# A routed-expert tower on one core: one scattered row for both choices, merged layer-norm scales, residual by a ratio, another order of the step

## Chip, cores, metric

One Trainium2 chip, one core. The metric is the time of one execution on the device in microseconds (us); lower is better.

## What is computed

128 sequences of 128 tokens, 128 features. Three parts follow one another; only the third matters here. `h` comes from a token embedding with three taps and a gated attention layer. Then:

```python
x1 = layernorm(x, ln1_g, ln1_b)              # x is layernorm(h), without scale and shift
q, k, v = x1 @ wq, x1 @ wk, x1 @ wv          # 8 heads of 16
p = softmax(q k^T * dh ** -0.5)
x = x + (p v) @ wo
x2 = layernorm(x, ln2_g, ln2_b)
probs = softmax(x2 @ wr)                     # 64 experts
gate_v, gate_i = top_k(probs, 2)             # gates normalised to sum 1
pos = rank of the token within its expert; keep = pos < 1024
buf[expert, pos] = x2
y = gelu(buf @ w1 + b1) @ w2 + b2
x = x + sum over the two choices of y * gate
return h + x
```

## The kernel before

**Stages.** Constants; a front block, in which the embedding and gated attention (`embedding`) and then the attention and routing (`front`) run as software pipelines over 32 groups of four sequences (512 tokens), the last four steps of the first overlapping the first of the second; `phase3`, the 64 experts; `phase4`, the weighted sum. All of `h` stays in SBUF (`s.h`).

**The attention and routing steps.** There is no planner: each engine has its own queue, written out by hand as `body(i)` for step i, and counting semaphores tie them (`wait_ge`; `after` is the same wait, left out while its value is not positive). In step i a queue works on several groups: statistics of group i (VectorE, `stats`, L965 and L969); their scales (GpSimd, L610 to L620); normalised input `n` and the copy `nn` of the first normalisation alone, which is the residual (ScalarE, L918, L939, group i-1); q, k, v (i-2); scores, row maximum, and the maximum's transpose (i-3); turned scores, exponential, weighted values (i-3 and i-4); output projection and residual sum `xa` (L774, L1049, i-5), statistics and scales of the second normalisation (L628 to L635) and the addition into `s.h` (L640); normalised rows (L892), the transpose of x2 (L810), the router's logits (i-6); top two, ranks, slots (VectorE, L1026 to L1079) and the scatter (i-7).

A group is treated in two halves (pairs of sequences), h = 0 and 1. One score bank `p_s` (four PSUM banks wide) carries, in turn, the scores (L687), which VectorE reduces to row maxima (`maxes`, L987), and the turned scores (L702), which ScalarE exponentiates (`exps`, L859); twice in a step. A second bank, `p_m`, carries the transposed maxima (`turn_max`, L712), read by `lower` (L995), and the transposed outputs (`turn_out`, L737), read by `normalise` (L1005, L1007), also twice. `b_x` serves q, k, v and the transpose of n; `b_y` the attention transpose, the output projection, x2 and the logits. The orders of the queues before:

- TensorE: scores(0), transpose of n, transpose of att, weigh(0), turned_scores(1), turn_max(0), output projection, q, turn_out(0), scores(1), ranks (L792, L796), k, x2, turned_scores(0), weigh(1), turn_max(1), v, logits (L829), turn_out(1).
- ScalarE: xt, att_t, unload(0), rows (L892), exps(1), q, kp, x2t, n, exps(0), unload(1), v, logits, nn.
- VectorE: maxes(0), top two, lower(0), index and one-hot (L1037, L1040), xa, normalise(0), statistics in, maxes(1), ranks and slots (L1062 to L1079), statistics out, lower(1), normalise(1).
- GpSimd: copy of the rows and payload (L600, L601), scales in, scales out, sum into `s.h`, eight scatters (L648, one for each sequence and choice).
- SP: zeroes `back` in 16 transfers while the steps run (L543).

A scale is a chain on GpSimd: variance plus eps, negated mean, a power with exponent -0.5 (L616, eight columns: both roots of the two nested normalisations; L632, four columns), and a product. A row in DRAM has 132 numbers: 128 features and, in column 128, the row of `back` to which the expert's output goes (2 x token + choice, an integer). Because that number differs between the two choices, each row exists twice in SBUF (`rows[b][:, t, choice, :]`).

**The experts.** For each expert the queues branch on its token count (`by_count`, L1174 to L1183): the first tile of 128 rows always; up to 256 tokens one more; up to 512 three more (FEW); above that three and four. Tokens are transposed (L1226, L1270), scaled (L1333, L1351), multiplied (L1238, L1264), passed through gelu (L1300, L1308), multiplied again (L1247, L1275), biased (L1342, L1356) and sent by index (L1380). L1336 and L1353 copy the index out of the rows.

Of the kernel before, what the change touches and what calls it, by code (L numbers as in the profile page):

```python
# [16 lines left out]
I32 = mybir.dt.int32  # L17
# [5 lines left out]
P = 128  # L23
# [18 lines left out]
NOWHERE = 1 << 24  # L42

# [21 lines left out]
def constants(nc, ctx, s, ins):  # L65
# [8 lines left out]
    s.expo = sb("expo", [P, 2 * G])  # L74
# [4 lines left out]
    with nc.Block() as block:  # L79
# [6 lines left out]
        def _(pool):  # L86
# [5 lines left out]
            pool.wait_ge(const_ready, 3)  # L92


def embedding(nc, s, ins, ctx, held):
# [84 lines left out]
    def gpsimd(pool):  # L180
# [5 lines left out]
        def body(i):  # L186
# [3 lines left out]
            if on(2):  # L190
# [12 lines left out]
                                        ve[:].rearrange("p a t -> p (a t)"), s.expo[:],  # L203
# [123 lines left out]
    def vector(dve):  # L327
# [3 lines left out]
        V.memset(zrow[:, :, P:P + 1].bitcast(I32), NOWHERE).then_inc(zero_made, 1)  # L331
# [87 lines left out]
def front(nc, s, ins, held):  # L419
# [21 lines left out]
    mv = several("mv", [P, G, 2])  # L441
    ve = sb("ve", [P, 2, G])
    nm = sb("nm", [P, G])
    rs = several("rs", [P, 4, G])
    n = several("n", [P, G, P])
    nn = several("nn", [P, G, P], count=4)
# [9 lines left out]
    with ExitStack() as place:  # L456
        zeros = sb("zeros", [P, BACK_PART])
        iota_e = sb("iota_e", [P, E], I32)
        iota_f = sb("iota_f", [P, E])
        payload = sb("payload", [P, SEQS, 2], I32)  # L460
# [12 lines left out]
        mv2 = several("mv2", [P, G, 2])  # L473
        ve2 = sb("ve2", [P, G])
        nm2 = sb("nm2", [P, G])
        rs2 = several("rs2", [P, 2, G])
        rows = several("rows", [P, G, 2, ROW], count=4)
# [22 lines left out]
        n_done, nn_done, nt_ps, xt_done = sem("n"), sem("nn"), sem("nt_ps"), sem("xt")  # L500
# [4 lines left out]
        bn2_done, mv2_done, ve2_done, pow2_done, rs2_done = (sem(x) for x in ("bn2", "mv2", "ve2", "pow2", "rs2"))  # L505
        n2_done, rows_done, x2_ps, x2_done, lg_ps, lg_done = (
            sem(x) for x in ("n2", "rows", "x2_ps", "x2", "lg_ps", "lg"))
# [8 lines left out]
        EARLY, MADE = 3, 15  # L516
# [3 lines left out]
        M_EVEN, M_ODD, ONE_EVEN, ONE_ODD = range(4)  # L520

# [4 lines left out]
        with nc.Block() as block:  # L526
# [20 lines left out]
            def _(pool):  # L547
# [14 lines left out]
                def late_constants():  # L562
# [6 lines left out]
                    make(nc_g.iota(iota_e[:], pattern=[[1, E]], base=0, channel_multiplier=0))  # L569
                    make(nc_g.iota(payload[:].rearrange("p s k -> p (s k)"), pattern=[[2 * P, SEQS], [1, 2]], base=0,  # L570
# [7 lines left out]
                    make(nc_g.tensor_copy(iota_f[:], iota_e[:]))  # L578
# [4 lines left out]
                def body(i):  # L583
# [7 lines left out]
                    r, c6, d6 = i - 6, (ph - 6) % 2, (ph - 6) % 4  # L591
# [5 lines left out]
                    if on(6):  # L597
# [62 lines left out]
            def _(pe):  # L660
                embed = emb.tensor(pe)

                def body(i):
# [65 lines left out]
                    def turn_out(h):  # L729
                        pair = 2 * x + h  # L730
                        pe.wait_ge(u_done, pair + 1)
                        if on(3):
                            pe.wait_ge(qa_done, pair + 3)
                        else:
                            after(pe, att_done, pair)
# [793 lines left out]
```

## Time and profile before

| | |
|---|---|
| runs, median of 3 | 1440.96 us (1440.32 to 1444.12) |
| profiled execution | 1433.21 us, its span 1431.4 us |
| embedding stage | about 0 to 340 us |
| attention and routing | about 340 to 963 us |
| experts | about 970 to 1350 us |
| weighted sum | about 1357 to 1431 us |
| busy over the span | TensorE 1140.8 (80%), VectorE 896.0 (63%), ScalarE 857.7 (60%), GpSimd 899.2 (63%) |
| TensorE clock granted | 0.945 of full over the span; full through nearly all of the attention steps |

The profile is of one execution, on one core. Busy time leaves out waits, branches and the issuing of DMAs. A row of the view in order of time has start, duration, engine, line, operation, output<-input; in square brackets how long the engine was idle before it and who ended that. PE is the matmul side of TensorE, PEld its weight loads, DVE VectorE, ACT ScalarE, POOL GpSimd. "issue" means that the profile shows nobody for whom the engine waited. Ends of matmuls are modelled.

### The profile page before, as it was taken

How to read it: one execution, taken by the hardware profiler on the slowest of the kernel's cores; microseconds unless marked ns; L12 is line 12 of the kernel's file. 1: busy time of each engine (PE TensorE's matmuls, PEld its weight loads, DVE VectorE, ACT ScalarE, POOL GpSimd, SP SyncE). 2: the span in 40 equal slices, each digit the busy share in tenths (PEclk: the TensorE clock that was granted, in tenths of full speed). 3: DMA queues.
4: the chain of work that ended last, by engine and by line, in shares of the span. 5: the costliest groups of instructions: out<-in, count | busy, mean ns of one | idle time of the engine just before them, and what ended most of it. 6: DMA issues, size and time to landing. Idle time of an engine off the chain costs nothing. (4 is left out here: it accounts for less than half of the span.)

```text
span 1431.4 us, 36087 instructions
## 1 busy us (share of the span) xinstructions
PE 1140.8 (80%) x11349; PEld 916.0 (64%) x11350; DVE 896.0 (63%) x2612; ACT 857.7 (60%) x1738; POOL 899.2 (63%) x1188
## 2 busy tenths in 40 slices
PE   0999999997889898888888888516898898888500
PEld 0688888875577676666666667415677787777400
DVE  2888888885578888888888878621222222223187
ACT  1777777775788777777777776303344434334265
POOL 6888888733348888887878887873253444443433
PEclk9999999999999999999999999758999999999855
DMA  7988888841001111111111111103525544435299
GB/s 208 279 254 266 259 263 265 251 130 67 2 35 62 65 71 54 52 45 44 40 42 39 38 40 42 37 10 90 181 83 190 183 151 144 154 99 186 74 363 328
DMA packets 112474, 185.56 MB, mean 130 GB/s; under 512 B 17287, under 2 KB 80310, under 8 KB 110256
## 3 DMA queue, kind: packets, MB, share of 16 engines
q1 hardware_dynamic: 87952, 134.75, 27.9%
q0 software_dynamic: 24352, 48.72, 11.4%
q8 instruction: 84, 1.38, 0.4%
q14 instruction: 86, 0.70, 0.2%
HBM read 92.00 MB, written 87.88 MB: 126 GB/s over the span
## 5 line engine op out<-in xcount | busy, mean ns | idle before, releaser
L648 POOL DMA_INDIRECT slots<-b_rows,b_sidx x256 | 259.5, 1014 | 75.5 <-issue 73.3
L1380 POOL DMA_INDIRECT back<-c_yl,c_dl x101 | 98.2, 972 | 158.3 <-DVE c_yl L1342 133.6
L214 POOL DMA_INDIRECT a_emb<-in_table,a_ids x128 | 145.9, 1140 | 41.5 <-issue 36.6
L1308 ACT ACTIVATE c_ht<-c_ph,c_b 128x128 f32<-128x128 f32 x256 | 73.0, 368 | 163.9 <-PE c_ph L1264 163.9
L987 DVE TENSOR_REDUCE b_mxp<-b_s 128x16 f32<-128x2048 f32 x64 | 146.7, 2293 | 19.7 <-PE b_s L687 18.6
L859 ACT ACTIVATE b_et<-b_s 128x2048 f32<-128x2048 f32 x64 | 119.2, 1862 | 4.3 <-PE b_s L702 4.3
L1300 ACT ACTIVATE c_htl<-c_ph,c_b 128x384 f32<-128x384 f32 (+2 forms) x132 | 75.8, 587 | 55.8 <-PE c_ph L1238 50.7
L1238 PE MATMUL c_ph<-c_xtl,w 128*128 128x384 f32 (+2 forms) x264 | 92.7, 502 | 14.8 <-DVE c_xtl L1333 14.8
L1380 POOL DMA_INDIRECT back<-c_y,c_d x64 | 62.1, 971 | 58.7 <-DVE c_y L1356 43.4
L702 PE MATMUL b_s<-b_qa,b_kp 32*128 32x128 f32 x2048 | 75.1, 283 | 29.7 <-DVE b_mxp L987 27.5
L905 ACT ACTIVATE b_kp<-b_x,b_side 128x512 f32<-128x512 f32 x64 | 46.3, 773 | 81.1 <-PE b_x L803 81.1
L702 PEld LDWEIGHTS b_s<-b_qa,b_kp 32*128 32x128 f32 x2048 | 62.9, 186 | 47.6 <-DVE b_mxp L987 47.4
L687 PE MATMUL b_s<-b_kp,b_q 32*128 32x256 f32 x1024 | 73.3, 400 | 18.2 <-ACT b_et L859 18.1
L1264 PE MATMUL c_ph<-c_xt,w 128*128 128x128 f32 x512 | 72.8, 287 | 15.0 <-issue 12.1
L1351 DVE TENSOR_SCALAR c_xt<-c_px,vec 128x128 f32<-128x128 f32 x64 | 26.2, 410 | 92.0 <-PE c_px L1270 92.0
L1238 PEld LDWEIGHTS c_ph<-c_xtl,w 128*128 128x128 f32 x264 | 46.3, 191 | 53.0 <-DVE c_xtl L1333 19.9
L1264 PEld LDWEIGHTS c_ph<-c_xt,w 128*128 128x128 f32 x512 | 64.6, 198 | 18.6 <-issue 16.3
L270 PEld LDWEIGHTS a_bank<-a_wo,a_vg 128*128 128x128 f32 x512 | 62.1, 192 | 15.9 <-issue 14.3
L892 ACT ACTIVATE b_rows<-b_xa,b_rs 128x128 f32<-128x128 f32 x128 | 52.8, 484 | 31.7 <-POOL b_rs L635 31.7
L1275 PE MATMUL c_py<-w,c_ht 128*128 128x128 f32 x512 | 69.7, 280 | 1.7 <-issue 1.7
L724 PE MATMUL b_v<-b_et,b_vone 128*32 128x128 f32 x2048 | 69.2, 276 | 0.3 <-DVE b_base L1066 0.3
L1247 PE MATMUL c_pyl<-w,c_htl 128*128 128x128 f32 x520 | 63.1, 279 | 6.3 <-ACT c_htl L1300 6.3
(171 smaller groups left out, 3145.7 us busy)
## 6 DMA issues: line engine op xcount, KB each, us to landing
w<-in_w SPq DMA_DIRECT2D x64, 576.0 KB
slots<-a_zrow SPq DMA_DIRECT2D x64, 528.0 KB
back<-b_zeros SPq DMA_DIRECT2D x16, 1024.0 KB
d_got<-back SPq DMA_DIRECT2D x32, 512.0 KB, 5.7
out<-d_res POOLq DMA_DIRECT2D x32, 256.0 KB, 5.4
a_prev<-a_emb SPq DMA_DIRECT2D x32, 224.0 KB
a_next<-a_emb SPq DMA_DIRECT2D x32, 224.0 KB
c_x<-slots SPq DMA_DIRECT2D x64, 66.0 KB
```

Of the source, the lines that this page charges most:

```text
L214: nc.gpsimd.indirect_dma_start(emb[e % AHEAD][:, t, :], None, ins["table"], bass.IndirectOffsetOnAxis(ap=ids[:, e * G + t:e * G + t + 1], ...
L648: nc_g.indirect_dma_start(ins["slots"], bass.IndirectOffsetOnAxis(ap=sidx[:, 2 * (z * G + t) + kk:2 * (z * G + t) + kk + 1], axis=0), rows ...
L687: last = nc.tensor.matmul(p_s[:, pair_cols(r4, half)], q[c][lane4, t * P:(t + 1) * P], kp[c][lane4, :, t * P:(t + 1) * P], start=True, sto ...
L702: last = nc.tensor.matmul(p_s[:, at:at + P], kp[buf][lane4, eo, t * P:(t + 1) * P], qa[h][lane4, 2 * half + eo, :], start=True, stop=True)
L859: nc.scalar.activation(et[h][:].rearrange("p a k n -> p (a k n)"), p_s[:], ACT.Exp).then_inc(ex_done, 1)
L987: V.tensor_reduce(mxp[:, 16:16 + 4 * P].rearrange("p (k r z) -> p r k z", k=4, z=32)[:, :, :, 0], p_s[:].rearrange("p (r k j) -> p r k j", ...
L1238: nc.tensor.matmul(p_h[ch][:, 0:n * P], w12[b1_][:, ch * P:(ch + 1) * P], xtl[:, first * P:(first + n) * P], start=True, stop=True).then_i ...
L1264: last = nc.tensor.matmul(p_h[b1_ % 2][:, ch * P:(ch + 1) * P], w12[b1_][:, ch * P:(ch + 1) * P], xt0[:], start=True, stop=True)
L1275: last = nc.tensor.matmul(p_y[:, 0:P], ht0[b2_ % 2][:, ch, :], w12[b2_][:, FF + ch * P:FF + (ch + 1) * P], start=(ch == 0), stop=(ch == FC ...
L1300: nc.scalar.activation(htl[:, ch, first * P:(first + n) * P], p_h[ch][:, 0:n * P], ACT.Gelu_apprx_tanh, bias=b1[:, bass.ds(e * FC + ch, 1) ...
L1308: nc.scalar.activation(ht0[b % 2][:, ch, :], p_h[b % 2][:, ch * P:(ch + 1) * P], ACT.Gelu_apprx_tanh, bias=b1[:, bass.ds(e * FC + ch, 1)]) ...
L1380: nc.gpsimd.indirect_dma_start(ins["back"], bass.IndirectOffsetOnAxis(ap=index, axis=0), rows, None, bounds_check=2 * TOKENS - 1, oob_is_e ...
```

## The change

1. The row has two more fields as floats: TOKEN (column 128, 2 x token) and CHOICE (column 129, the index of the first choice). Each token has one row in SBUF, and both scatters send it. The copies on GpSimd go; ScalarE writes the two fields. In the experts VectorE works out the index: token + (choice is not this expert).
2. The scales of the group that enters and of the one that leaves are made by one chain on GpSimd, one power of up to twelve columns for eight and four. Two small products are new: `root` and `ratio`.
3. `nn` goes. The residual is n times `ratio`, added in the residual sum: four `scalar_tensor_tensor` operations in place of one `tensor_tensor`.
4. Another order of the step on TensorE, ScalarE and VectorE; turn_out(1) and normalise(1) of a group move into the next step.
5. In the experts the middle case is two tiles wide up to 384 tokens; above 384 it is three and four.

```diff
-        rows = several("rows", [P, G, 2, ROW], count=4)
+        rows = several("rows", [P, G, ROW], count=4)
...
-                    if on(6):
-                        pool.wait_ge(n2_done, r + 1)
-                        nc_g.tensor_copy(rows[d6][:, :, 1, 0:P], rows[d6][:, :, 0, 0:P]).then_inc(rows_done, 1)
-                        nc_g.tensor_copy(rows[d6][:, :, :, P:P + 1].bitcast(I32).rearrange("p t k a -> p t (k a)"),
-                                         payload[:, bass.ds(r * G, G), :]).then_inc(rows_done, 1)
+                    if on(0) or on(5):
+                        lo, hi = (OUT if on(5) else IN), (IN if on(0) else OUT)
+                        if on(0):
+                            pool.wait_ge(mv_done, G * i + G)
+                        if on(5):
+                            pool.wait_ge(mv2_done, G * f + G)
+                        after(pool, rs_done, i)
+                        after(pool, ratio_done, min(i, GROUPS))
+                        after(pool, n_done, min(i - 1, GROUPS))
+                        after(pool, n2_done, i - 6)
+                        nc_g.tensor_scalar(ve[:, lo:hi + 1, :], mv[b][:, lo:hi + 1, :, 1], EPS, None, ALU.add).then_inc(ve_done, 1)
+                        if on(0):
+                            nc_g.tensor_scalar(ve[:, R_IN, :], mv[b][:, IN, :, 1], 1.0 + EPS, EPS * EPS,
+                                               ALU.mult, ALU.add).then_inc(ve_done, 1)
+                        nc_g.tensor_scalar(nm[:, lo:hi + 1, :], mv[b][:, lo:hi + 1, :, 0], -1.0, None, ALU.mult).then_inc(ve_done, 1)
+                        nc_g.tensor_tensor(rs[b][:, cols, :].rearrange("p a t -> p (a t)"), ve[:, cols, :].rearrange("p a t -> p (a t)"),
+                                           s.expo[:, 0:(top_col + 1 - lo) * G], ALU.pow).then_inc(pow_done, 1)
+                        if on(0):
+                            nc_g.tensor_tensor(root[:], ve[:, R_IN, :], rs[b][:, R_IN, :], ALU.mult).then_inc(root_done, 1)
+                        nc_g.tensor_tensor(rs[b][:, B_OUT + lo:B_OUT + hi + 1, :], nm[:, lo:hi + 1, :],
+                                           rs[b][:, R_OUT + 2 * lo:R_OUT + 2 * hi + 1:2, :], ALU.mult).then_inc(rs_done, 1)
+                        if on(0):
+                            nc_g.tensor_tensor(ratio[i % 6][:], rs[b][:, R_ONE, :], root[:], ALU.mult).then_inc(ratio_done, 1)
...
                         pool.wait_ge(slot_done, z + 1)
-                        pool.wait_ge(rows_done, 2 * z + 2)
+                        pool.wait_ge(n2_done, z + 1)
+                        pool.wait_ge(token_done, z + 1)
+                        pool.wait_ge(choice_done, z + 1)
...
-                                    rows[d7][:, t, kk, :], None, bounds_check=SLOTS - 1,
+                                    rows[d7][:, t, :], None, bounds_check=SLOTS - 1,
...
+                        nc.scalar.copy(rows[d6][:, :, TOKEN], payload[:, r * G:(r + 1) * G]).then_inc(token_done, 1)
...
+                    if on(7):
+                        act.wait_ge(ixf_done, o + 1)
+                        nc.scalar.copy(rows[d7][:, :, CHOICE], ixf[:, :, 0]).then_inc(choice_done, 1)
...
-                        V.tensor_tensor(xa[e][:], b_y[:].rearrange("p (t n) -> p t n", t=G), nn[(ph - 5) % 4][:],
-                                        ALU.add).then_inc(xa_done, 1)
+                        for t in range(G):
+                            last = V.scalar_tensor_tensor(xa[e][:, t, :], n[f % 5][:, t, :], ratio[f % 6][:, t:t + 1],
+                                                          b_y[:, t * P:(t + 1) * P], ALU.mult, ALU.add)
+                        last.then_inc(xa_done, 1)
...
-                    with eng.If_cmp(count, (FIRST + FEW) * P, "IS_GT"):
+                    with eng.If_cmp(count, (FIRST + TWO) * P, "IS_GT"):
                         work(((0, FEW), (FEW, MORE)))
                     with eng.Else():
-                        work(((0, FEW),))
+                        work(((0, TWO),))
...
-                        nc.vector.tensor_copy(d0[:, bass.ds(i, 1)], x0[ph][:, P:P + 1].bitcast(I32)).then_inc(d0_done, 1)
+                        nc.vector.scalar_tensor_tensor(d0[:, bass.ds(i, 1)], x0[ph][:, CHOICE:CHOICE + 1],
+                                                       s.experts[:, bass.ds(i, 1)], x0[ph][:, TOKEN:TOKEN + 1],
+                                                       ALU.not_equal, ALU.add).then_inc(d0_done, 1)
```

The orders after the change (the moved pieces are the same code):

- TensorE: scores(0), weigh(0), transpose of n, turn_out(1) of group i-5, turned_scores(1), turn_max(0), q, transpose of att, scores(1), k, output projection, turn_out(0), ranks, turned_scores(0), turn_max(1), v, x2, weigh(1), logits.
- ScalarE: xt, unload(0), exps(1), q, att_t, rows, token, kp, choice, n, exps(0), x2t, unload(1), v, logits.
- VectorE: maxes(0), normalise(1) of group i-5, top two, statistics in, lower(0), index and one-hot, maxes(1), xa, normalise(0), statistics out, ranks and slots, lower(1).
- GpSimd: merged scales, sum into `s.h`, eight scatters.

`turn_max` of half h waits for `att_done` of the pair two before it, which `normalise` gives; that wait is unchanged.

## Rows read from the trace of the kernel before

**Rows 1.** One steady step: length, busy PE, PEld, DVE, ACT, POOL, clock, DMA, GB/s.
```profile
598.91:616.82 17.91, 15.74 (x234) 12.33 (x230) 14.73 (x48) 14.01 (x26) 14.48 (x21) 1.00 0.20 74
```

**Rows 2.** GpSimd in order of time: start us, us, instruction, idle time before.
```profile
614.97 0.63 POOL L600 COPY b_rows<-b_rows 128x512 f32<-128x512 f32 x1
...
615.82 0.24 POOL L610 TENSOR_SCALAR b_ve<-b_mv 128x4 f32<-128x4 f32 x1
...
616.82 1.67 POOL L616 TENSOR_TENSOR b_rs<-b_ve,expo 128x8 f32<-128x8 f32 x1 [0.18 <-POOL b_nm L613]
...
618.96 0.23 POOL L628 TENSOR_SCALAR b_ve<-b_mv 128x4 f32<-128x4 f32 x1
...
619.68 1.04 POOL L632 TENSOR_TENSOR b_rs<-b_ve,expo 128x4 f32<-128x4 f32 x1 [0.18 <-POOL b_nm L629]
...
621.05 1.27 POOL L640 TENSOR_TENSOR h_all<-b_xa,h_all 128x512 f32<-128x512 f32 x1
```

**Rows 3.** The power of the first scales: all 32, and one start.
```profile
L616 POOL TENSOR_TENSOR b_rs<-b_ve,expo x32: 1665/1674/1677, 322.0 to 849.2; 128x8 f32<-128x8 f32 x32
...
438.50 1.68 POOL L616 TENSOR_TENSOR b_rs<-b_ve,expo 128x8 f32<-128x8 f32 x1 [0.18 <-POOL b_nm L613]
```

**Rows 4.** Waits from 436 to 865 us: in total us, times, longest.
```profile
POOL slots L648 <- issue: 54.5, 187, 1.2
...
ACT b_rows L892 <- POOL b_rs L635: 18.4, 20, 1.5
```

**Rows 5.** GpSimd in order of time, wind-down of the stage.
```profile
881.90 0.24 POOL L628 TENSOR_SCALAR b_ve<-b_mv 128x4 f32<-128x4 f32 x1 [1.61 <-DVE b_mv L969]
...
961.81 0.97 POOL L648 DMA_INDIRECT slots<-b_rows,b_sidx  x1 [0.30 <-issue]
```

**Rows 6.** Residual sum and its kin: groups (xcount | busy us, mean ns), pieces.
```profile
L1457 DVE SCALAR_TENSOR_TENSOR d_part<-d_got,gates,h_all 128x128 f32<-128x128 f32 x128 | 36.6, 346 | 17.3 <-DMA d_got<-back 16.3 <-issue 0.3
...
L1049 DVE TENSOR_TENSOR b_xa<-b_y,b_nn 128x512 f32<-128x512 f32 x32 | 21.9, 684 | 2.2 <-ACT b_rows L892 1.7 <-PE b_y L774 0.4
...
1362.91 1.06 DVE d_part L1457 x4
...
616.28 1.67 ACT L939 ACTIVATE b_nn<-h_all,b_rs 128x128 f32<-128x128 f32 x4
```

**Rows 7.** Steady steps in order of time: the users of the score bank.
```profile
606.05 0.26 DVE L1005 RECIPROCAL b_rd<-b_m 128x16 f32<-128x16 f32 x1
...
606.34 0.42 DVE L1007 TENSOR_TENSOR b_att<-b_m,b_rd 128x256 f32<-128x256 f32 x1
...
609.58 0.60 PE L810 MATMUL b_y<-ident,b_rows 128*128 128x128 f32 x4
...
611.54 1.08 PE L724 MATMUL b_v<-b_et,b_vone 128*32 128x128 f32 x32
...
613.94 1.00 PE L829 MATMUL b_y<-b_wr,b_x2t 128*128 128x64 f32 x8
...
617.50 2.29 DVE L987 TENSOR_REDUCE b_mxp<-b_s 128x16 f32<-128x2048 f32 x1 [0.39 <-PE b_s L687]
...
619.85 1.17 PE L702 MATMUL b_s<-b_qa,b_kp 32*128 32x128 f32 x32 [0.38 <-DVE b_mxp L987]
...
622.69 1.85 ACT L859 ACTIVATE b_et<-b_s 128x2048 f32<-128x2048 f32 x1
...
624.68 1.15 PE L687 MATMUL b_s<-b_kp,b_q 32*128 32x256 f32 x16 [0.88 <-ACT b_et L859]
```

**Rows 8.** A middle expert in order of time; the copy of the index.
```profile
1117.65 2.85 PE L1238 MATMUL c_ph<-c_xtl,w 128*128 128x384 f32 x8 [1.04 <-DVE c_xtl L1333]
...
1121.27 2.94 PE L1247 MATMUL c_pyl<-w,c_htl 128*128 128x128 f32 x24 [0.76 <-ACT c_htl L1300]
...
1123.94 0.97 PEld L1264 LDWEIGHTS c_ph<-c_xt,w 128*128 128x128 f32 x8
...
L1353 DVE COPY c_d<-c_x 128x1 int32 x60 | 8.6, 144 | 0.1
```

More of the change, by code:

```diff
@@ L440, in front @@
     bn = sb("bn", [P, G, 6])
[L441 to L446, printed above, removed]
+    mv = several("mv", [P, 2, G, 2])
+    ve = sb("ve", [P, 3, G])
+    rs = several("rs", [P, 5, G])
+    nm = sb("nm", [P, 2, G])
+    root = sb("root", [P, G])
+    ratio = several("ratio", [P, G], count=6)
+    n = several("n", [P, G, P], count=5)
     xt = sb("xt", [P, N])
@@ L826, in body @@
                     if on(6):
+                        pe.wait_ge(n2_done, r + 1)
+                        if on(5):
+                            pe.wait_ge(xa_done, f + 1)
+                        after(pe, lg_done, r)
+                        for t in range(G):
+                            last = nc.tensor.transpose(b_y[:, t * P:(t + 1) * P], rows[d6][:, t, 0:P], s.ident[:])
+                        last.then_inc(x2_ps, 1)
+                    if on(4):
+                        if on(7):
+                            pe.wait_ge(cb_done, 2 * o + 2)
+                        weigh(1)
+                    if on(6):
                         pe.wait_ge(x2_done, r + 1)
@@ L901, in body @@
                         nc.scalar.activation(q[b][:], b_x[:], ACT.Copy, scale=float(DH) ** -0.5).then_inc(q_done, 1)
+                    if on(5):
+                        act.wait_ge(at_ps, f + 1)
+                        after(act, wo_ps, f)
+                        nc.scalar.copy(att_t[:], b_y[:]).then_inc(at_done, 1)
+                    if on(6):
+                        act.wait_ge(rs_done, r + 6)
+                        if on(10):
+                            act.wait_ge(scattered[d6], (quad + (ph - 6) // 4) * (16 * SCATTERS))
+                        for t in range(G):
+                            last = nc.scalar.activation(rows[d6][:, t, 0:P], xa[c6][:, t, :], ACT.Identity,
+                                                        bias=rs[a][:, B_OUT, t:t + 1], scale=rs[a][:, R_OUT, t:t + 1])
+                        last.then_inc(n2_done, 1)
+                        nc.scalar.copy(rows[d6][:, :, TOKEN], payload[:, r * G:(r + 1) * G]).then_inc(token_done, 1)
+                    if on(2):
                         act.wait_ge(k_ps, g + 1)
@@ L1021, in body @@
                         maxes(0)
+                    if on(5):
+                        normalise(f, 1)
                     if on(7):
```

228 lines of the change are left out of this document (89 added, 139 removed).

## The prediction

> **What bounds the kernel now.** I read the page first, to split the span: the embedding stage, the attention and routing stage (over 40% of the span), the experts, the final sum. The change touches the second in every step and the third in its middle case. Then I read one steady step of the second stage by engine [rows 1]. No engine is full by busy time: the columns show TensorE 15.74 of 17.91 us, VectorE 14.73, ScalarE 14.01, GpSimd 14.48, at full granted clock. Busy time does not name the bound, so next come GpSimd's instructions in order of time [rows 2]. There the reader should see that each instruction begins when its predecessor ends: up to 0.2 us inside the chain of powers, about 0.3 us ahead of each of the eight scatters, and this idle time is put down to "issue", not to another engine: 54.5 us over 187 scatters [rows 4]. Who waits for whom says the same from the other side: ScalarE waited 18.4 us in 20 steps for the scales that GpSimd makes [rows 4]. GpSimd's queue sets the step. Its length is (849.2 - 438.50) / 23 = 17.86 us, from the first full interval to the last [rows 3]; the intervals in which the same queue carries scales and scatters together number 25.
>
> **What the change takes from GpSimd.** (a) The copy of the row for the second expert and of the payload, L600 and L601, go: from 614.97 to 615.82 is 0.85 us [rows 2]. The number of scatters and their bytes stay, since each row is still sent twice. (b) Two chains of scales become one. Now L610 to L640 takes 621.05 - 615.82 = 5.23 us [rows 2]. Afterwards: the three small operations 1.00 (615.82 to 616.82; a few more elements each, which I cost at nothing); the power and the product behind it, 618.96 - 616.82 = 2.14, with twelve columns for eight in the power, so 0.63 more (1.67 against 1.04 for four columns fewer); then two new products, root and ratio, at 0.29 each, which is what the power and product leave after the power (2.14 - 1.67 - 0.18). Sum 1.00 + 2.14 + 0.63 + 0.58 = 4.35, saved 0.88. If the power cost nothing for more columns it would be 1.51, if it cost a whole second call (1.21 with its wait) 0.30. Together 1.73 us, and a GpSimd step of 16.13.
>
> **What is next.** A stall that goes is worth only the distance to the next bound, so I lay out the new order by hand. The score bank has one copy and four users per half step. After the change the longest ring that I find is: first row maximum 2.29, turned scores 1.17, exponential 1.85, second scores 1.15, second maximum 2.29 [rows 7]; then the residual sum and normalise(0) on VectorE; then turn_max(1), which needs normalise(0) of the same bank, and behind it on TensorE's queue v, x2, weigh(1), the logits, and the next scores 1.15. Normalise is 0.26 + 0.42 [rows 7]. The TensorE block without x2 ran from 611.54 to 614.94 = 3.40 in the old order, x2 adds 0.60 [rows 7]. The residual sum is the open price: one addition of 512 elements at 0.68 becomes four operations of 128 with a scalar from memory and one input in PSUM. The same operation on SBUF is 0.346 alone, but four in a row took 1.06 [rows 6]. I take 1.06; the ends are 0.68 (no more than the addition) and 4 x 0.346 = 1.38. The Trainium skill, page "VectorE: DVE Perf Modes", section "The TRN2 errata", holds that such operations pay a fixed extra latency per instruction, which a single large tile pays once and many small tiles pay each; taken at its word that is the 1.38 end, where the four in a row show 1.06. The ring: 8.75 + 1.06 + 0.68 + 3.40 + 0.60 + 1.15 = 15.64, and six hand-overs between engines at 0.06 (617.50 + 2.29 to 619.85 [rows 7]) make 16.0. So this ring and GpSimd's queue end within 0.13 us of each other. Two bounds that close to each other never mesh perfectly, so I take 16.3 us a step.
>
> **What hides the rest.** ScalarE loses the second normalised copy, L939, 1.67 us a step [rows 6], and gains two tiny copies (token, choice), at most a quarter of that each: about 13.2 us of work, hidden in 16.3. VectorE goes from 14.73 to 15.1 [rows 1, 6]: also hidden, but with 1.2 us left it is the thinnest cover; if that fails the step grows one for one. The moved steps issue the same matmuls. turn_out(1) and normalise(1) slip into the next step: they add to the latency of a group, not to the rate, and scores(0) and weigh(0) run ahead of them. The new waits of the scatters (row, token, choice) stand behind scales and the sum on GpSimd, whose queue then holds eight scatters; what they wait for is made at least a ScalarE pass earlier. The two constants made at the start lie beside the first load. The zeroing and its DMAs do not change. SP's queue is passed by no moved step.
>
> **Sum for this stage.** 25 x (17.86 - 16.3) = 39 us. In the wind-down the queue of GpSimd is again full after one wait of 1.61 us at 881.90, and its last scatter starts at 961.81 [rows 5]; four copies of 0.85 fall out of that stretch: 3.4 us. The steps before the first scatter are not full on GpSimd; I count nothing there, and up to 4 us in the range because ScalarE has less to do.
>
> **Experts.** The middle case is that of 257 to 512 tokens, three tiles wide now. Counting the routing of the reference on its inputs finds four such experts, with 352, 372, 374 and 375 tokens, all at most 384, so all four become two wide and none moves up to seven. One such expert holds TensorE from 1117.65 to 1123.94 [rows 8]. A third of the 24 second matmuls goes, a third of the 2.67 us from 1121.27 on: 0.9. The first part of 3.62 us shrinks by something between nothing and a third (1.2); I take 0.8, and 0.1 for a transpose. 1.8 x 4 = 7 us, with 4 to 9 in the range. The index is now computed instead of copied (0.144 a piece [rows 8]); at worst 0.346; 64 experts and 33 later units make 0.2 x 97 = 19 us if nothing hid it, but TensorE does not wait for it and the send is queued on an engine with gaps in this stage: nothing.
>
> **Total.** 39 + 3 + 7 = 49 us. Against the profiled execution, 1433.2 (span 1431.4 plus 1.8 around it), that is 1384; the median of the runs shown is 1441.0, 7.8 higher than the profiled one, so as a median 1392.
>
> **Rivals.**
> - The ring is longer than I drew it. ScalarE's end to TensorE's start is 0.14, not 0.06 (622.69 + 1.85 to 624.68 [rows 7]); the four residual operations may cost their full 1.38; and the exponential, which in the old order started 1.67 us after its scores were there (619.85 + 1.17 to 622.69) because ScalarE was at other work, may keep a quarter of that: 15.64 + 0.32 + 6 x 0.14 + 0.4 = 17.2 us. Then 25 x 0.66 + 3 + 7 = 27 and 1414. For it: VectorE would hold 15.4 of 17.2 and every step has such small gaps. Against it: the new order puts nothing but two short ScalarE operations ahead of that exponential. Chance 0.2.
> - No gain in the steps. By busy time VectorE is ahead of GpSimd in the step (14.73 against 14.48 [rows 1]) and the change gives it 0.38 more. If it were the bound, 25 x 0.38 = 9.5 would be lost and 7 + 3 won: 1441. Against it speak its waits in the step, 3.2 us, and GpSimd's none. Chance 0.04. (The Trainium skill, "Perfetto Trace Analysis", section "Identifying the Most-Contended Engine", says that the engine of highest occupancy is the one to optimise first, and its occupancy reading is this rival; the waits here contradict it.)
> - Slower. ScalarE now waits in the middle of its step for the index of the first choice, and behind that wait are queued the normalised input and the exponential of the next half, without which the next scores cannot start. VectorE makes the index after the routing maxima and the statistics. It decides when the step passes 17.86 + (3 + 7 + 4.3) / 25 = 18.4, that is, once that index comes 2.1 us later than a step of 16.3 has room for. At 2.6 the step is 18.9 and the time 1441 + 26 - 10 = 1457. For it: by order alone the index may stand as late as 11 us into VectorE's 15.1 (2.29 + 1.06 + 0.68 lie behind it). Against it: it stands ahead of the second maximum, and in the old trace VectorE is at most one short wait behind. Chance 0.04.
> - The routing counts differ from mine, and middle experts go up to seven tiles instead of down to two: each would add about 4/3 of its 6.3 us, 8 us; four of them 34, which leaves 39 + 3 - 34 = 8 us, 1433. Chance 0.01.
> The forecast keeps 0.71, of which 0.1 is for more than 55 us saved.
>
> **Numbers.** Own range of the forecast: step 16.1 with 9 for the experts and 4 early, 44 + 3 + 9 + 4 = 60, 1381; step 16.8, 27 + 3 + 4 = 34, 1407. With the next rival the range is 1377 to 1416. A measurement of this kernel tells about 0.3%, 4.3 us, from no change. Faster: 0.71 + 0.2 + 0.01, less a little for the unknown, 0.91; same 0.05; slower 0.04.
>
> **What would show it.** Steady steps from one long power to the next at 16.3 (16.1 to 16.8); a power of 2.3 us; GpSimd still without waits for others or with waits under 0.3; the residual group near 1.06; VectorE near 93% busy in the step. Wrong would be: TensorE waiting at turn_max(1) for normalise(0) by more than 1 us, GpSimd waiting for the statistics each step (the ring rules), ScalarE waiting ahead of the choice copy, or an expert stage that is not 4 to 9 us shorter.

## The result, and the profile after

The changed kernel takes 1381.62 us (median of 4 runs, 1381.43 to 1385.74) where the kernel before takes 1442.43 (4 runs, 1440.32 to 1444.12): a ratio of 0.9592, 95% interval 0.9566 to 0.9617, 60.8 us less. The forecast was 1392, 49 less, with a range of 1377 to 1416. The profiled execution after is 1381.74 us long (span 1380.0), at the median; the one of before was 1433.21 (span 1431.4), 9 us under it. So the two traces account for 51.4 us only, and the rest needs the last experiment.

One steady step, by engine (length, busy PE, PEld, DVE, ACT, POOL, clock, DMA, GB/s), against [rows 1]:

```profile
614.04:630.16 16.12, 15.53 (x238) 12.41 (x230) 14.61 (x51) 12.70 (x23) 13.14 (x16) 1.00 0.23 81
```

The step is 16.12 us for 17.91. TensorE's work is what it was (15.53 against 15.74), but its busy time now fills 96% of the step. The same in GpSimd's view, in order of time, and all powers of the run in one row, against [rows 2, 3]:

```profile
420.42 2.30 POOL L621 TENSOR_TENSOR b_rs<-b_ve,expo 128x12 f32<-128x12 f32 x1 [0.18 <-POOL b_nm L616]
...
435.34 0.70 POOL L614 TENSOR_SCALAR b_ve<-b_mv 128x4 f32<-128x4 f32 x1
436.12 0.24 POOL L616 TENSOR_SCALAR b_nm<-b_mv 128x8 f32<-128x8 f32 x1
436.54 2.30 POOL L621 TENSOR_TENSOR b_rs<-b_ve,expo 128x12 f32<-128x12 f32 x1 [0.18 <-POOL b_nm L616]
...
614.04 2.30 POOL L621 TENSOR_TENSOR b_rs<-b_ve,expo 128x12 f32<-128x12 f32 x1 [0.18 <-POOL b_nm L616]
...
617.05 1.26 POOL L637 TENSOR_TENSOR h_all<-b_xa,h_all 128x512 f32<-128x512 f32 x1
618.48 1.10 POOL L647 DMA_INDIRECT slots<-b_rows,b_sidx  x1 [0.17 <-issue]
...
628.63 0.25 POOL L612 TENSOR_SCALAR b_ve<-b_mv 128x8 f32<-128x8 f32 x1
628.96 0.70 POOL L614 TENSOR_SCALAR b_ve<-b_mv 128x4 f32<-128x4 f32 x1
629.74 0.24 POOL L616 TENSOR_SCALAR b_nm<-b_mv 128x8 f32<-128x8 f32 x1
630.16 2.30 POOL L621 TENSOR_TENSOR b_rs<-b_ve,expo 128x12 f32<-128x12 f32 x1 [0.18 <-POOL b_nm L616]
...
807.79 2.30 POOL L621 TENSOR_TENSOR b_rs<-b_ve,expo 128x12 f32<-128x12 f32 x1 [0.18 <-POOL b_nm L616]
```
```profile
L621 POOL TENSOR_TENSOR b_rs<-b_ve,expo x37: 1041/2302/2332, 321.9 to 884.0; 128x12 f32<-128x12 f32 x27, 128x8 f32<-128x8 f32 x5, 128x4 f32<-128x4 f32 x5
```

The power of twelve columns takes 2.30, as forecast. From the power at 436.54 to the one at 807.79 lie 23 steps, as between 438.50 and 849.2 before [rows 3]: 16.14 us each. One chain takes 1.53 up to the power (628.63 to 630.16) and 3.01 from there on (read one step earlier, 614.04 to 617.05), 4.54 in all against 5.23 before.

The waits from 436 to 824 us (total, times, longest), against [rows 4]:

```profile
ACT b_xt L878 <- PE b_x L757: 55.3, 24, 2.3
POOL slots L647 <- issue: 55.0, 188, 1.3
DVE b_mxp L984 <- PE b_s L686: 31.2, 25, 1.3
ACT b_et L858 <- PE b_s L701: 18.4, 24, 0.8
...
PE b_s L701 <- DVE b_mxp L984: 9.1, 24, 0.4
```
```profile
PE b_s L686 <- ACT b_et L858: 4.9, 24, 0.2
```
```profile
POOL b_ve L612 <- issue: 1.2, 5, 0.3
```

ScalarE's wait for GpSimd's scales, 18.4 in 20 steps before, is gone. ScalarE and VectorE now wait for TensorE. GpSimd still hardly waits at the head of its chain (1.2 us in all). So busy time and waits both point to TensorE, with GpSimd right behind it. In order of time, the step has two halves of different kinds:

```profile
615.36 1.15 PE L686 MATMUL b_s<-b_kp,b_q 32*128 32x256 f32 x16
...
616.58 2.29 DVE L984 TENSOR_REDUCE b_mxp<-b_s 128x16 f32<-128x2048 f32 x1 [1.27 <-PE b_s L686]
...
618.92 1.17 PE L701 MATMUL b_s<-b_qa,b_kp 32*128 32x128 f32 x32 [0.38 <-DVE b_mxp L984]
...
620.16 1.88 ACT L858 ACTIVATE b_et<-b_s 128x2048 f32<-128x2048 f32 x1 [0.77 <-PE b_s L701]
...
622.18 1.15 PE L686 MATMUL b_s<-b_kp,b_q 32*128 32x256 f32 x16 [0.21 <-ACT b_et L858]
...
623.39 2.29 DVE L984 TENSOR_REDUCE b_mxp<-b_s 128x16 f32<-128x2048 f32 x1
...
625.60 1.11 DVE L1057 SCALAR_TENSOR_TENSOR b_xa<-b_n,b_ratio,b_y 128x128 f32<-128x128 f32 x4
...
626.42 1.17 PE L701 MATMUL b_s<-b_qa,b_kp 32*128 32x128 f32 x32
...
626.91 0.42 DVE L1004 TENSOR_TENSOR b_att<-b_m,b_rd 128x256 f32<-128x256 f32 x1
...
627.52 0.66 PE L711 MATMUL b_m<-ident,b_mxp 128*128 128x128 f32 x4
...
627.69 1.88 ACT L858 ACTIVATE b_et<-b_s 128x2048 f32<-128x2048 f32 x1
...
629.54 0.78 ACT L927 ACTIVATE b_x2t<-b_y,vec 128x512 f32<-128x512 f32 x1
...
630.45 0.97 PEld L829 LDWEIGHTS b_y<-b_wr,b_x2t 128*128 128x128 f32 x8 [0.20 <-ACT b_x2t L927]
...
631.48 1.15 PE L686 MATMUL b_s<-b_kp,b_q 32*128 32x256 f32 x16
```

From 615.36 to 622.18 the score bank goes round: scores, maxima, turned scores, exponential, scores; TensorE idles twice (0.38, 0.21). That is 6.82 us. From 622.18 to 631.48, 9.30 us, TensorE runs twelve pieces of work (with that second scores) with one gap of 0.20 ahead of the logits. normalise(0) ends at 627.33, 0.19 ahead of turn_max(1).

The gap ahead of the logits is a wait for ScalarE, and it stands in every step:

```profile
PEld b_y L829 <- ACT b_x2t L927: 4.8, 24, 0.2
```

ScalarE starts the second exponential (627.69) as soon as the turned scores are there (626.42 + 1.17) and the normalised input has been written, makes `x2t` right behind it (629.54), and only then can the logits start. So up to the second turned scores the order of TensorE's queue sets the pace; behind them the way through ScalarE ends 0.2 us after TensorE's own work.

The wind-down and a middle expert, against [rows 5, 8]:

```profile
916.40 0.97 POOL L647 DMA_INDIRECT slots<-b_rows,b_sidx  x1 [0.30 <-issue]
```
```profile
1074.38 1.99 PE L1240 MATMUL c_ph<-c_xtl,w 128*128 128x256 f32 x8 [1.02 <-DVE c_xtl L1335]
1077.03 2.05 PE L1249 MATMUL c_pyl<-w,c_htl 128*128 128x128 f32 x16 [0.66 <-ACT c_htl L1302]
1078.92 1.06 PE L1266 MATMUL c_ph<-c_xt,w 128*128 128x128 f32 x8
```

Where the 51.4 us of the two traces lie (for before: 438.50, 849.2, 961.81, 1431.4). The forecast's 39 us stood for 25 steps of 1.56 us; 23 of them are the steady ones, one lies ahead of them and one behind:

| part | before | after | saved | forecast |
|---|---|---|---|---|
| up to the power of the first full step | 438.5 | 436.5 | 2.0 | 1.6 |
| 23 steady steps | 410.7 | 371.3 | 39.4 | 35.9 |
| from there to the last scatter | 112.6 | 108.6 | 4.0 | 5.0 |
| last scatter to the end | 469.6 | 463.6 | 6.0 | 7 |

### The profile page after: what moved, and what is told of

Same layout as the page of the kernel before. It is cut to its first block and busy times, and to the rows that moved or that the text cites. A ratio compares the mean times of both kernels' runs of the same rounds, so it can differ in the third digit from the quotient of the medians.

```text
span 1380.0 us, 35920 instructions
## 1 busy us (share of the span) xinstructions
PE 1136.7 (82%) x11313; PEld 921.5 (67%) x11314; DVE 896.9 (65%) x2708; ACT 816.0 (59%) x1674; POOL 859.5 (62%) x1077
## 5 line engine op out<-in xcount | busy, mean ns | idle before, releaser
L647 POOL DMA_INDIRECT slots<-b_rows,b_sidx x256 | 255.0, 996 | 75.9 <-issue 74.7
L1384 POOL DMA_INDIRECT back<-c_yl,c_dl x97 | 94.3, 973 | 155.3 <-DVE c_yl L1344 131.4
L1302 ACT ACTIVATE c_htl<-c_ph,c_b 128x384 f32<-128x384 f32 (+3 forms) x132 | 73.6, 574 | 55.2 <-PE c_ph L1240 53.1
L1240 PE MATMUL c_ph<-c_xtl,w 128*128 128x384 f32 (+3 forms) x264 | 91.5, 498 | 14.2 <-DVE c_xtl L1335 13.5
L621 POOL TENSOR_TENSOR b_rs<-b_ve,expo 128x12 f32<-128x12 f32 (+2 forms) x37 | 75.7, 2047 | 6.8 <-POOL b_nm L616 6.8
L1266 PEld LDWEIGHTS c_ph<-c_xt,w 128*128 128x128 f32 x512 | 64.8, 198 | 18.4 <-issue 14.3
L1344 DVE TENSOR_TENSOR c_yl<-c_py,w 128x384 f32<-128x384 f32 x12 | 6.7, 558 | 99.8 <-PE c_py L1249 99.8
L878 ACT ACTIVATE b_xt<-b_x,vec 128x512 f32<-128x512 f32 x32 | 24.9, 777 | 75.8 <-PE b_x L757 74.1
```

The costliest lines, as they stand in the source:

```text
L621: nc_g.tensor_tensor(rs[b][:, cols, :].rearrange("p a t -> p (a t)"), ve[:, cols, :].rearrange("p a t -> p (a t)"), s.expo[:, 0:(top_col + ...
L647: nc_g.indirect_dma_start(ins["slots"], bass.IndirectOffsetOnAxis(ap=sidx[:, 2 * (z * G + t) + kk:2 * (z * G + t) + kk + 1], axis=0), rows ...
L1240: nc.tensor.matmul(p_h[ch][:, 0:n * P], w12[b1_][:, ch * P:(ch + 1) * P], xtl[:, first * P:(first + n) * P], start=True, stop=True).then_i ...
L1266: last = nc.tensor.matmul(p_h[b1_ % 2][:, ch * P:(ch + 1) * P], w12[b1_][:, ch * P:(ch + 1) * P], xt0[:], start=True, stop=True)
L1302: nc.scalar.activation(htl[:, ch, first * P:(first + n) * P], p_h[ch][:, 0:n * P], ACT.Gelu_apprx_tanh, bias=b1[:, bass.ds(e * FC + ch, 1) ...
L1384: nc.gpsimd.indirect_dma_start(ins["back"], bass.IndirectOffsetOnAxis(ap=index, axis=0), rows, None, bounds_check=2 * TOKENS - 1, oob_is_e ...
```

## The experiments

Ratios are to the kernel before on the same chip in the same session (median 1443.66 us for e1 to e4, 1437.02 for e5 to e8, 1441.12 for e9 to e12), so ratios can be compared across sessions and times less well; the change itself has 0.9592. "Step" is the mean of 23 steps between the powers in the profiled execution, as above. It repeats: 17.86 in both executions of the kernel before, 16.14 in the change and in e4, which leaves the steps as they are.

### The two parts alone: work and order

**e1_old_no_second_row.** The old kernel without the copy of the features into the second choice's row, which is left out (the payload is still copied). It tests whether GpSimd's queue set the old step.

```diff
-                        nc_g.tensor_copy(rows[d6][:, :, 1, 0:P], rows[d6][:, :, 0, 0:P]).then_inc(rows_done, 1)
...
-                        pool.wait_ge(rows_done, 2 * z + 2)
+                        pool.wait_ge(rows_done, z + 1)
```

> The kernel before, without the copy of the features into the second choice's row (L600, 0.65 us of GpSimd a step, 32 times); the second rows stay zero, so the second choices' values are left out. If GpSimd's queue sets the old step, each step with a full queue shortens by the whole copy: period 17.86 to 17.2, some 30 steps, 18 to 20 us less. Rival (the old order of the other engines sets the step, GpSimd only looks full): no change, within 4 us.

1427.78 us, ratio 0.9889 (0.9853 to 0.9925). Step 17.19 for 17.86: 0.67 less for an operation of 0.63 to 0.66. GpSimd's queue did set the old step.

**e3_new_work_old_order.** All of the change but the order of the step: one row, merged scales, residual by ratio, two tiles, in the old orders of TensorE, ScalarE and VectorE.

> The changed kernel with the old order of TensorE, ScalarE and VectorE. If GpSimd alone sets both steps, the period is 16.1 as in the changed kernel and the time 1382. My theory is that the old order has a floor of its own above that: its steps ahead of the first scatter already take 16.0 without any routing work. Then the period is 16.6 to 17.6 and the time 13 to 38 us above the changed kernel. Rival (order worth nothing): 1382 within 4.

1412.14 us, ratio 0.9783 (0.9747 to 0.9818). Step 17.13. GpSimd now waits, and TensorE waits for the row maxima:

```profile
PEld b_s L701 <- DVE b_mxp L982: 49.0, 47, 1.7
...
POOL b_ve L612 <- issue: 38.0, 24, 2.0
PE b_s L701 <- DVE b_mxp L982: 37.2, 47, 1.4
```

**e2_old_work_new_order.** The old work (two rows, two chains of scales, `nn`) in the new order.

> The kernel before with the new order of TensorE, ScalarE and VectorE alone; two chains of scales, both copies of the row and the second normalised input stay. If GpSimd's queue sets the old step, the period stays 17.86 and the time within 4 us of before (before the first scatter up to 4 us may be won). Rival (order sets it): most of the 60 us is won here, period near 16.2.

1437.22 us, ratio 0.9966 (0.9942 to 0.9989). Step 18.05. The time is 5 us shorter all the same, mainly because the first full step comes 6.6 us earlier (power at 431.89 for 438.50). ScalarE waits for GpSimd's scales more than twice as much as before:

```profile
POOL slots L648 <- issue: 52.3, 179, 1.2
ACT b_rows L899 <- POOL b_rs L635: 39.9, 19, 2.8
```

The four steps side by side:

| | old work on GpSimd | new work |
|---|---|---|
| old order | 17.86 | 17.13 |
| new order | 18.05 | 16.14 |

Work alone is worth 0.73 us a step, order alone costs 0.19, both together give 1.72. The old order has a floor of its own at 17.13, only 0.7 below the 17.86 that GpSimd set: in e3 GpSimd has the whole relief and stands waiting 38.0 us in 24 steps at the head of its chain. (That floor is measured with the new work in it, the longer residual sum too; with the old work it is at most the 17.19 of e1.) The new order is worth 1 us a step, but only once GpSimd is out of its way. Most of e2's 0.19 lies in GpSimd's own queue: its L628 has a mean of 0.46 us for 0.23 before, because in about half of the steps it falls on an operation of VectorE, an effect that the last section takes up.

### What sets the new step

**e7_new_one_add.** The ratio is left out: one addition in place of the four multiply-adds. It takes 0.4 us out of the ring on which the forecast rested.

```diff
-                        for t in range(G):
-                            last = V.scalar_tensor_tensor(xa[e][:, t, :], n[f % 5][:, t, :], ratio[f % 6][:, t:t + 1],
-                                                          b_y[:, t * P:(t + 1) * P], ALU.mult, ALU.add)
-                        last.then_inc(xa_done, 1)
+                        V.tensor_tensor(xa[e][:], b_y[:].rearrange("p (t n) -> p t n", t=G), n[f % 5][:],
+                                        ALU.add).then_inc(xa_done, 1)
```

> The changed kernel with the residual sum as one addition of n instead of four with the ratio (the ratio, very near 1, is left out): 0.4 us less on VectorE. My prediction drew VectorE's second maximum, residual sum and normalise(0) into the longest ring; if so, the period falls by up to 0.4 and 5 to 10 us go. If TensorE is busy with its own queue in that stretch, as the trace of after suggests, nothing: within 3 us of the changed kernel.

1380.74 us, ratio 0.9592 (0.9545 to 0.9640). Step 16.14. No change; VectorE's wait for the scores grew instead, from 31.2 to 40.6 us:

```profile
DVE b_mxp L984 <- PE b_s L686: 40.6, 25, 1.7
```

**e5_new_no_sum.** GpSimd's addition of `xa` into `h` is left out.

```diff
-                        hs = s.h[:, bass.ds(f * G, G), :]
-                        nc_g.tensor_tensor(hs, xa[c5][:], hs, ALU.add).then_inc(sum_done, 1)
...
-                        after(dve, sum_done, f - 1)
```

> The changed kernel without the addition into h on GpSimd (1.43 us of its queue a step); the output lacks that term, the routing is untouched. The trace shows three things ending within 0.2 us of each other: GpSimd's queue (16.0 of 16.12), TensorE's queue from scores(1) to the next scores(0), and ScalarE's chain to x2t. If GpSimd still sets the step, it falls towards 15 and 20 us go. If TensorE's queue and the score ring set it (my theory now, nobody waits for GpSimd), the period stays 16.1 and only the wind-down gains, some 3 to 8 us.

1377.26 us, ratio 0.9570 (0.9522 to 0.9617). Step 16.17: the 1.3 us taken from GpSimd became waits, and its step did not shrink:

```profile
POOL slots L645 <- issue: 69.1, 178, 1.8
...
POOL b_ve L612 <- issue: 11.8, 22, 0.9
```

The 3 to 8 us expected in the wind-down did not come: the last scatter starts at 916.26 for 916.40.

**e9_new_both_lighter.** Both of these edits.

> The changed kernel, with the two edits that changed nothing when each was made alone put together: the addition of the residual rows on GpSimd is left out (h stays at its input, so the outputs are those of another computation), and the four multiply-adds with the ratio are one plain addition (the ratio is left out). GpSimd has 1.3 us less in each step and VectorE 0.4 us less in the ring. If TensorE's queue sets the step of 16.14 us, the step stays within 0.05 us of it and the time within 3 us of the changed kernel's. If GpSimd and the ring through the residual each set it and each hid the other's relief, the step falls to 15.7 to 15.8 us and the time by 8 to 10 us.

1381.5 us, ratio 0.9583 (0.9551 to 0.9615). Step 16.13. Neither hid the other: with GpSimd 1.3 and VectorE 0.4 us lighter, the step is the same.

**e8_new_more_tensor_late.** turn_out(0), four transposes in the second half of the step, is issued twice.

```diff
-                        for k4 in range(4):
+                        for k4 in range(8 if h == 0 else 4):
+                            k4 = k4 % 4
```

> The changed kernel with the four transposes of turn_out(0) done twice, 0.4 us of TensorE between scores(1) and turned_scores(0) in each step. If TensorE's queue sets the second half of the step: 0.4 to 0.5 us a step over some 30 steps, 11 to 15 us above the changed kernel. If the ring of the prediction (through the second maximum and the residual sum) sets it, TensorE has room there: within 3 us.

1392.93 us, ratio 0.9685 (0.9634 to 0.9737). Step 16.57, 0.43 more: ahead of the second turned scores TensorE's work is paid in full. No work was added behind them, where the way through ScalarE ends last. And now GpSimd waits at the head of its chain in 21 steps for 5 before:

```profile
POOL b_ve L612 <- issue: 10.3, 21, 0.6
```

**e10_new_more_tensor_early.** The transposes of `n`, four matmuls in the first half, are issued twice.

```diff
-                        for t in range(G):
+                        for t in range(2 * G):
+                            t = t % G
```

> The changed kernel with the four transposes of the normalised rows in the first half of TensorE's step issued twice (the second time onto the same bank, with the same values), some 0.42 to 0.5 us more of TensorE's work per step. The same work put into the second half cost 0.43 us per step. If what sets the first half is the ring of the scores (scores, maxima, turned maxima, scores) and TensorE idles in it for 0.38 and 0.21 us, the step grows by 0 to 0.1 us and the time by 0 to 3 us. If TensorE as a whole is the bound, wherever the work stands, the step grows by 0.4 us and the time by about 10 us.

1387.84 us, ratio 0.9619 (0.9589 to 0.9649). Step 16.25: 0.11 more, a quarter of what the same number of transposes cost in the second half. TensorE's wait for the maxima, 9.1 us in the change, is no longer among its waits; the 0.38 a step that it had there took the transposes in. The profiled time is 7.5 longer than the change's, of which 23 x 0.11 = 2.5 are steady steps; 2 of the rest come before the last scatter (920.93 for 916.40, 4.5 in all) and 3 after it, which lies in the spread below.

**e6_new_more_gpsimd.** A power of two columns more on GpSimd in each step.

```diff
+                        nc_g.tensor_tensor(extra[:], s.experts[:, 1:3], s.expo[:, 0:2], ALU.pow).then_inc(extra_done, 1)
```

> The changed kernel with one more power of two columns on GpSimd in each step that adds into h, about 0.7 us. GpSimd had about 0.1 us left, so both theories expect 0.6 us a step more, 25 steps and the wind-down: 15 to 21 us above the changed kernel. If GpSimd had real slack, nothing. With the run without the sum this tells whether the queue is a bound, a near bound or neither.

1387.32 us, ratio 0.9655 (0.9600 to 0.9710). Step 16.35, 0.21 more, less than expected for an operation of 0.69. Another row of GpSimd tells why:

```profile
L616 POOL TENSOR_SCALAR b_ve<-b_mv x32: 192/193/712, 321.3 to 813.2; 128x4 f32<-128x4 f32 x32
```

In the changed kernel the same operation (L614) has a median of 688 ns; here it has 193. The added power makes the next chain start half a microsecond later, past something that had held this operation (the last section shows what), and gets 0.5 us back. The net 0.2 goes into the step whole. So GpSimd's queue has next to no slack either. That it would be the bound at once if TensorE were lighter is an inference; no run takes work from TensorE.

**e11_new_late_copies.** ScalarE's copies of token and choice are moved behind that of the logits.

> The changed kernel with ScalarE's two small copies into the rows (token and choice, 0.08 us each from start to start) moved behind the copy of the logits. If ScalarE's chain from the exponential to the transposed rows for the router is part of what sets the step, the step falls by up to 0.16 us and the time by up to 4 us. If TensorE's queue sets it alone, nothing changes (within 1.5 us); should the scatter then wait for the choice, which is written some 6 us later in the step, GpSimd starts its scatters later and the time rises.

1384.14 us, ratio 0.9599 (0.9573 to 0.9624). Step 16.14, no change. ScalarE reaches the second exponential early and waits there for TensorE, so the exponential and `x2t` behind it come no sooner:

```profile
628.16 1.88 ACT L858 ACTIVATE b_et<-b_s 128x2048 f32<-128x2048 f32 x1 [0.33 <-PE b_s L701]
```

### The experts, and the spread of the kernel before

**e4_new_three_wide.** The change with the middle case three tiles wide again.

```diff
-                    with eng.If_cmp(count, (FIRST + TWO) * P, "IS_GT"):
+                    with eng.If_cmp(count, (FIRST + FEW) * P, "IS_GT"):
...
-                        work(((0, TWO),))
+                        work(((0, FEW),))
```

> The changed kernel with the middle case three wide again and seven wide from 513 tokens, as before. One middle expert holds TensorE 6.29 us instead of 4.54 (1.75 us), and there are four: 7 us more than the changed kernel if TensorE is the bound of the expert stage, all of it before the last expert. Rival (the loads of weights or the sends set the stage): within 2 us of the changed kernel.

1391.07 us, ratio 0.9641 (0.9611 to 0.9671). From its last scatter (916.73) to its end (1387.5) it takes 470.8 us, 7.2 more than the change.

**e12_old_again.** The kernel before, unchanged.

> The kernel before, unchanged, once more: what two profiled executions and two sets of runs of one kernel differ by. If the 9 us between its profiled execution (1433.2) and its median (1442.4) belong to its ordinary scatter from run to run, this profiled execution lands anywhere from 1433 to 1445, the steps between the powers of GpSimd being as long as before (17.86 us) or some of them longer, and the ratio is 1.00 within 0.4%. If they belong to the profiling, this one lands at 1433 again, with the median at 1440 or more.

1442.68 us, ratio 0.9997 (0.9979 to 1.0015). The profiled execution is 1442.7 (span 1440.9) where the one of before was 1433.2. The steps are the same (17.86) and the last scatter starts 1.4 later (963.20); 8.1 us come behind it, among the experts. Two stretches of 40 us there, first in the old profile and then in this one:

```profile
1000.00:1040.00 40.00, 32.38 (x221) 28.04 (x222) 9.18 (x30) 14.19 (x40) 11.26 (x12) 0.96 0.54 177
...
1080.00:1120.00 40.00, 35.47 (x251) 30.13 (x250) 11.38 (x38) 17.64 (x51) 16.66 (x18) 1.00 0.55 177
```
```profile
1000.00:1040.00 40.00, 28.90 (x180) 24.11 (x179) 8.36 (x29) 14.09 (x40) 8.72 (x9) 0.87 0.56 181
...
1080.00:1120.00 40.00, 34.98 (x230) 30.34 (x229) 9.44 (x32) 14.83 (x43) 14.10 (x15) 0.91 0.50 164
```

The column behind the counts is TensorE's granted clock: 0.96 and 1.00 against 0.87 and 0.91, with fewer matmuls done. Over the eight stretches from 1000 to 1320 us the clock that was missing adds up to 0.12 x 40 = 4.8 us of full speed in the first execution and 0.26 x 40 = 10.4 in this one. If TensorE sets the pace there, that is up to 5.6 of the 8.1 us; how much of the difference the clock really makes, and what made it fall, is not shown. What is shown is that nearly all of the difference lies in the expert stage, and that the profiled execution of before stood at the low end of it. From the last scatter to the end the profiled executions show 469.6, 473.4, 477.7 and 478.7 us with the old experts (before, e2, e12, e1), and 460.9 to 466.6, mean 464.6, in the nine with the new ones. The means differ by 10.3 us.

## Why the prediction was right or wrong

- **GpSimd's queue set the old step: right.** e1 shows it, one for one. But its 17.86 was only 0.7 above the floor of the old order (e3), which the prediction did not look for: its sum went straight to the new order's ring.
- **GpSimd's new chain: 4.35 forecast, 4.54 measured.** The power was exact (2.30). The three small operations in front of it take 1.53 for 1.00. Not because of the "few more elements each, which I cost at nothing": L612 with eight columns takes 0.25 where four took 0.24. One of them, L614, has 0.70 for 0.19, held by a neighbour on VectorE that the price left out (last section). Root and ratio came out cheaper, 3.01 in place of 2.14 + 0.63 + 0.58 = 3.35 from the power on. The 0.19 did not lengthen the queue as a whole: the rest of it was forecast at 17.86 - 0.85 - 5.23 = 11.78 and fits into 16.14 - 4.54 = 11.60.
- **The next bound was drawn wrong, though its length was near.** The prediction's ring runs through the second maxima, the residual sum and normalise(0) into turn_max(1). e7 took 0.4 us out of it, e9 took as much from it and 1.3 from GpSimd, and the step stayed. What the prediction had wrong is the path. Between the second scores and turn_max(1) the ring is closed by TensorE's own queue, which is 0.19 us longer than the way through VectorE; and ahead of the logits by ScalarE's exponential and `x2t`, which end 0.20 after TensorE's own work and stand nowhere in the sum. That the sum of 16.0 came close is luck: these ways are nearly equal in length. e8 against e10 shows the shape: TensorE's work between the second scores and the second turned scores is paid in full, in the first half it is mostly covered by the waits of the score ring.
- **"Two bounds that close never mesh perfectly, so I take 16.3": mis-sized, 16.14 measured.** The bounds (TensorE's queue with the score ring and ScalarE's `x2t`, GpSimd's queue, VectorE's way) lie within 0.2 us of one another, and the step is 0.14 above the sum of 16.0 and 0.01 above the 16.13 forecast for GpSimd. That term is 0.16 x 25 = 4 us of the error.
- **The residual sum: 1.06 taken, 1.11 measured** (625.60 above), nearer to four in a row [rows 6] than to 4 x 0.346 = 1.38: the profile gives each of them 0.341, but they start 0.26 apart and overlap. The Trainium skill ("VectorE: DVE Perf Modes", "The TRN2 errata") says that many small tiles pay the fixed extra latency each, a large one once. The trace agrees that small ones cost more, 1.11 for the 0.68 of the one addition that they replace, but not that this comes to 1.38. For the time of the kernel no value mattered: e7.
- **Wind-down and early steps.** Behind the steady steps 4.0 for 5.0. Ahead of them 2.0 for 1.6, but as the difference of two larger terms that the prediction did not have. The power of the step in which scatters begin comes 2.8 later than before (420.42 for 417.66), and that step then takes 16.1 for 20.8; in the old one GpSimd waits 2.66 for VectorE's statistics (below). e2 and e3 part this by cause: the power of the first full step is at 431.89 with the new order alone and at 446.29 with the new work alone, for 438.50 before (442.29 and 439.80 in e1 and e12) and 436.54 after. So in these steps the new work costs time and the new order wins it back.

```profile
417.66 1.67 POOL L616 TENSOR_TENSOR b_rs<-b_ve,expo 128x8 f32<-128x8 f32 x1 [0.18 <-POOL b_nm L613]
...
422.56 0.23 POOL L628 TENSOR_SCALAR b_ve<-b_mv 128x4 f32<-128x4 f32 x1 [2.66 <-DVE b_mv L969]
```

- **The experts: 7 forecast, 6.0 in the two traces, 7.2 by e4's trace, 10.3 between the means of thirteen.** One middle expert holds TensorE for 4.54 us (1074.38 to 1078.92) for 6.29 before, 1.75 each as forecast (1.8). Why the means differ by more is not settled; the same old experts scatter by nearly as much, 469.6 to 478.7. The index as a computed value takes 0.21 for 0.14, and no delay by it shows: e4, with it and the old width, takes 470.8, within the range of the old experts.
- **The offset.** The prediction added the 7.8 us between the median and the profiled execution of before to the time after. e12 shows that this was one execution's expert stage, at the low end of its scatter; the runs after lie at the profiled time. Of the 10.4 us by which the forecast of 1392 was high, this is the largest part: the forecast for the profiled execution, 1384, missed by 2.3 only.
- **The rivals.** The longer ring (17.2) did not come: the exponential starts at once behind its scores (618.92 + 1.17 to 620.16), so the quarter of the old delay was not kept. The rival by busy time said that VectorE bounds the old step and that nothing is won; 60.8 us were won, and e1 shows that it was GpSimd. The rule named there (the Trainium skill, "Perfetto Trace Analysis", "Identifying the Most-Contended Engine") picks the engine of the highest occupancy, and judges TensorE by its weight loads and by how much of its peak it uses instead of by busy matmuls. The traces do not bear it out here. Before, VectorE's 14.73 of 17.91 stands ahead of GpSimd's 14.48 and of 12.33 of weight loads [rows 1], and GpSimd set the step: its gaps between scatters, 0.30 each, do not count as busy. After, VectorE's 14.61 of 16.12 stands ahead of 12.41 of weight loads, and e7, which gave VectorE 0.4 us back, won nothing. ScalarE never waited for the choice.

## What to carry to other kernels

Relieving the engine that sets a step is worth only the distance to the next bound, so measure that floor first (e3: 0.7 us), and judge a new order only together with the relief: here each part alone gave 0.7 and -0.2 us a step, both 1.7. To find which of several nearly equal bounds holds, take work from each and add work to each in either half of the step: waits that grow on the relieved engine say that it was not the one. And do not carry the distance between one profiled execution and the median from one kernel to another; first find the stage in which the two executions differ.

## What the runs showed of the hardware

A small operation on GpSimd is held by a neighbour on VectorE. In most of the steady steps L614, which reads and writes 128x4 numbers, takes 0.70 us; in e6, where the extra power makes the chain start later, it takes 0.19. In the slow case it starts with this one of VectorE and ends with it:

```profile
628.93 0.68 DVE L1076 TENSOR_TENSOR b_pm<-b_cb,b_oh 128x512 f32<-128x512 f32 x1
```

L1076 runs from 628.93 to 629.61 and L614 from 628.96 to 629.66. The same trace has the contrast. Of the 24 executions of L614 from 435 to 807 us, 20 start inside L1076, and each of these ends 0.04 to 0.06 us behind its end: one that starts 0.17 into it takes 0.56, one that starts 0.26 into it 0.47. The other four start behind it and take 0.19 to 0.20. In e3, where the two never meet, every L614 of the steady steps takes 0.19.

```profile
694.35 0.19 POOL L614 TENSOR_SCALAR b_ve<-b_mv 128x4 f32<-128x4 f32 x1
```

Both inputs of L1076 lie in SBUF. The Trainium skill ("SBUF — State Buffer", "Who interferes with whom") says that a VectorE instruction with two inputs in SBUF contends with a GpSimd instruction that reads SBUF, and that the pair of ports they share is an exclusive lock; the trace agrees, 0.70 against 0.19. In e2 it is L628 that meets another such operation (L1048 there, the comparison that makes the one-hot `oh`, from 560.83): 0.76 for 0.23 at 560.86. In the kernel before, the product (L1067 there, from 610.89) fell on a scatter, which took 1.32 us for 0.97.

The forecast priced the small operations in a stretch without such a neighbour. It cost the change nothing that could be measured, since e9 shows GpSimd not to be the bound, but it used up the slack that GpSimd would have had (0.5 us), and e6 shows that a shift of the chain gets it back.
